# Routing weights spread by DMAs through DRAM, a fourth bank for experts' outputs, and a new order of first products and last sums

### Which function is being tuned?

```python
logits = jnp.einsum('bsd,ed->bse', tgt, Wr) + br
top_v, top_i = jax.lax.top_k(logits, 2)
top_w = jax.nn.softmax(top_v, axis=-1)
router_w = jnp.sum(jax.nn.one_hot(top_i, n_exp) * top_w[..., None], axis=-2)
h = jax.nn.relu(jnp.einsum('bsd,efd->bsef', tgt, W1) + b1)
o = jnp.einsum('bsef,edf->bsed', h, W2) + b2
tgt2 = jnp.einsum('bsed,bse->bsd', o, router_w)
return _layer_norm(tgt + tgt2, gamma, beta)
```

### What was edited?

The routing weights stay in plain fp32 (no high and low part). They are turned on TensorE as before, copied to `wT`, stored to a DRAM tensor, and read back by four DMAs that repeat rows over all 128 partitions: expert 0, expert 1, experts 2 and 3, experts 4 to 7. The selecting matrix, its products and ScalarE's copies are gone. Experts' outputs rotate through four banks. The first hidden products take all the high operands of a pair of blocks first, and the low operand after them. `weigh_expert(5)` stands between the halves of the last split, one pair of sums moves into the last `expert_out`, and GpSimd's adds wait for other counts of `hl_sb`.

```diff
+ROUTES = [(0, 1), (1, 1), (2, 2), (4, 4)]
+    routes = nc.dram_tensor("routes", (E, S), F32, kind="Internal").ap()
-        wsel = sb("wsel", [128, E * 128], F32R)
-        wc = sb("wc", [128, 2, 2 * E], F32R)
-        wT = sb("wT", [128, S], F32R)
+        wc = sb("wc", [128, 2, E])
+        wT = sb("wT", [E, S])
-        OUT = [bank(n) for n in (0, 1, 7)]
+        OUT = [bank(n) for n in (0, 1, 7, 2)]
...
+            sp.wait_ge(s["wT_sb"], 1)
+            sp.dma_start(routes, wT[:]).then_inc(s["routes_out"], 16)
+            sp.wait_ge(s["routes_out"], 16)
+            for e, n in ROUTES:
+                sp.dma_start(wbc[:, e:e + n], routes[e:e + n].unsqueeze(0).to_broadcast([128, n, S])).then_inc(s[f"wbc_in{e}"], 16)
...
+            def first_hidden():
+                pe.wait_ge(s["x3h_sb"], 1)
...
+                for p in range(2):
+                    for f in (2 * p, 2 * p + 1):
+                        dst, w = KS[p][:, (f % 2) * S:(f % 2) * S + S], slice(f * 128, (f + 1) * 128)
+                        pe.matmul(dst, w1h[:, w], x3h[:], start=f % 2 == 0, stop=False, skip_group_check=True)
+                        pe.matmul(dst, w1l[:, w], x3h[:], start=False, stop=False, skip_group_check=True)
+                    if p == 0:
+                        pe.wait_ge(s["x3l_sb"], 1)
+                    for f in (2 * p, 2 * p + 1):
+                        dst, w = KS[p][:, (f % 2) * S:(f % 2) * S + S], slice(f * 128, (f + 1) * 128)
+                        pe.matmul(dst, w1h[:, w], x3l[:], start=False, stop=True, skip_group_check=True).then_inc(s["h_ps"], 1)
+            def add_turned(e):
+                pe.wait_ge(s["te_sb"], e + 1)
+                for qt in range(2):
+                    pe.matmul(Z[qt], half(te[e % 5], qt), ident, start=e == E - 3, stop=False, skip_group_check=True)
             def expert_out(e):
-                if e >= 3:
-                    pe.wait_ge(s["te_sb"], e - 2)
+                if e >= 4:
+                    pe.wait_ge(s["te_sb"], e - 3)
+                if e == 3:
+                    pe.wait_ge(s["wT_sb"], 1)
...
                 for f in range(FB):
+                    if (e, f) == (E - 1, 2):
+                        add_turned(E - 3)
...
-            hidden(0)
+            first_hidden()
-                if 2 <= e <= E // 2 + 1:
...
-                    for k in range(2):
-                        g = 2 * (e - 2) + k
-                        last = pe.matmul(bank(2, k * S), wsel[:, g * 128:g * 128 + 128], wT[:], start=True, stop=True)
-                    last.then_inc(s["wbc_ps"], 1)
                 expert_out(e)
-            for e in (E - 3, E - 2):
...
+            add_turned(E - 2)
...
-                if e - 3 < E // 2:
-                    copy(wbc[:, 2 * e - 6:2 * e - 4].rearrange("p e q -> p (e q)"), bank(2, 0, 512), "wbc_ps", e - 2, "wbc_sb")
...
-                done(dve.tensor_tensor(rw[:], rsel[:, :, 0], rsel[:, :, 1], ALU.add))
-                settle()
-                done(dve.tensor_copy(wc[:, :, 0:E], rw[:]))
-                settle()
-                dve.tensor_tensor(wc[:, :, E:2 * E], rw[:], wc[:, :, 0:E].bitcast(F32), ALU.subtract).then_inc(s["weights_sb"], 1)
+                dve.tensor_tensor(wc[:], rsel[:, :, 0], rsel[:, :, 1], ALU.add).then_inc(s["weights_sb"], 1)
...
-                dve.wait_ge(s["wbc_sb"], e // 2 + 1)
+                dve.wait_ge(s[f"wbc_in{routes_of(e)}"], 16)
...
-            for e in range(2, E):
-                if e == E - 1:
-                    weigh_expert(e - 3)
-                split(e)
-                if 3 <= e < E - 1:
-                    weigh_expert(e - 3)
-            for e in range(E - 3, E):
-                weigh_expert(e)
+            for e in range(2, E - 1):
+                split(e)
+                if 3 <= e <= 5:
+                    weigh_expert(e - 3)
+                if e >= 5:
+                    weigh_expert(e - 2)
+            split(E - 1, (0,))
+            weigh_expert(5)
+            split(E - 1, (1,))
+            weigh_expert(6)
+            weigh_expert(7)
...
             for e in range(E - 3):
-                if e == 3:
-                    pool.wait_ge(s["hl_sb"], 2 * E)
+                pool.wait_ge(s["hl_sb"], (10, 12, 12, 14, 16)[e])
```

More of the change, by code:

```diff
@@ L65, with routes_of @@
 WIDTH = {(0, 1): 64 + 128, (0, 0): 128, (1, 1): S, (1, 0): S}
+ROUTES = [(0, 1), (1, 1), (2, 2), (4, 4)]
+def routes_of(e):
+    return max(first for first, _ in ROUTES if first <= e)
 def kbank(p):
@@ L165, in program @@
         x3T, x3h, x3l = ctxT, hi["k"], lo["k"]
-        lg, rw = (sb(n, [128, 2, E]) for n in ("lg", "rw"))
+        lg = sb("lg", [128, 2, E])
         chosen, rsel = (sb(n, [128, 2, 2, E]) for n in ("chosen", "rsel"))
@@ L447, in _ @@
             KS = [BK[:, 3 + n] for n in range(4)]
+            def first_hidden():
+                pe.wait_ge(s["x3h_sb"], 1)
+                pe.wait_ge(s["w1h_sb"], 4)
+                pe.wait_ge(s["w1l_sb"], 4)
+                for p in range(2):
[8 more added lines that the diff above has]
+                        pe.matmul(dst, w1h[:, w], x3l[:], start=False, stop=True, skip_group_check=True).then_inc(s["h_ps"], 1)
             def hidden(e, fs=range(FB)):
@@ L457, in hidden @@
                     dst, w = KS[2 * (e % 2) + f // 2][:, (f % 2) * S:(f % 2) * S + S], slice((FB * e + f) * 128, (FB * e + f + 1) * 128)
[L458 to L461, removed]
                     pe.matmul(dst, w1h[:, w], x3h[:], start=True, stop=False)
                     pe.matmul(dst, w1l[:, w], x3h[:], start=False, stop=False)
-                    if e * FB + f == 0:
-                        pe.wait_ge(s["x3l_sb"], 1)
                     pe.matmul(dst, w1h[:, w], x3l[:], start=False, stop=True).then_inc(s["h_ps"], 1)
+            def add_turned(e):
+                pe.wait_ge(s["te_sb"], e + 1)
+                for qt in range(2):
+                    pe.matmul(Z[qt], half(te[e % 5], qt), ident, start=e == E - 3, stop=False, skip_group_check=True)
             def expert_out(e):
-                if e >= 3:
-                    pe.wait_ge(s["te_sb"], e - 2)
+                if e >= 4:
+                    pe.wait_ge(s["te_sb"], e - 3)
+                if e == 3:
+                    pe.wait_ge(s["wT_sb"], 1)
                 if e % 2 == 0:
@@ L476, in expert_out @@
                     pe.wait_ge(s["x3l_sb"], 1)
-                dst = OUT[e % 3]
+                dst = OUT[e % 4]
                 for f in range(FB):
                     w = slice((FB * e + f) * 128, (FB * e + f + 1) * 128)
+                    if (e, f) == (E - 1, 2):
+                        add_turned(E - 3)
                     if f % 2 == 0:
@@ L648, in _ @@
                     for qt in range(2):
-                        last = pe.transpose(BK[0:2 * E, 2, qt * 128:qt * 128 + 128], wc[:, qt].bitcast(F32), ident)
+                        last = pe.transpose(BK[0:E, 2, qt * 128:qt * 128 + 128], wc[:, qt], ident)
                     last.then_inc(s["wT_ps"], 1)
@@ L653, in _ @@
                     hidden(e + 1)
-                if 2 <= e <= E // 2 + 1:
[L655 to L659, removed]
-                    for k in range(2):
-                        g = 2 * (e - 2) + k
-                        last = pe.matmul(bank(2, k * S), wsel[:, g * 128:g * 128 + 128], wT[:], start=True, stop=True)
-                    last.then_inc(s["wbc_ps"], 1)
                 expert_out(e)
-            for e in (E - 3, E - 2):
-                pe.wait_ge(s["te_sb"], e + 1)
-                for qt in range(2):
-                    pe.matmul(Z[qt], half(te[e % 5], qt), ident, start=e == E - 3, stop=False)
+            add_turned(E - 2)
             pe.wait_ge(s["acc_sb"], E - 3)
             for qt in range(2):
-                pe.matmul(Z[qt], half(acc, qt), ident, start=False, stop=False)
+                pe.matmul(Z[qt], half(acc, qt), ident, start=False, stop=False, skip_group_check=True)
             for qt in range(2):
                 pe.wait_ge(s["te_sb"], E + qt)
-                pe.matmul(Z[qt], half(te[(E - 1) % 5], qt), ident, start=False, stop=True).then_inc(s["zT_ps"], 1)
+                pe.matmul(Z[qt], half(te[(E - 1) % 5], qt), ident, start=False, stop=True, skip_group_check=True).then_inc(s["zT_ps"], 1)
         @block.scalar
@@ L815, in _ @@
             relu(2)
-            act.wait_ge(s["wT_blank"], 1)
-            copy(wT[0:2 * E], BK[0:2 * E, 2, 0:S], "wT_ps", 1, "wT_sb")
+            copy(wT[:], BK[0:E, 2, 0:S], "wT_ps", 1, "wT_sb")
             for e in range(3, E):
                 relu(e)
-                if e - 3 < E // 2:
-                    copy(wbc[:, 2 * e - 6:2 * e - 4].rearrange("p e q -> p (e q)"), bank(2, 0, 512), "wbc_ps", e - 2, "wbc_sb")
         @block.vector
@@ L970, in router_weights, with split @@
                 settle()
-                done(dve.tensor_tensor(rw[:], rsel[:, :, 0], rsel[:, :, 1], ALU.add))
-                settle()
-                done(dve.tensor_copy(wc[:, :, 0:E], rw[:]))
```

(13 more changed lines are left out.)

### What did one profiled run look like?

The page is one execution under the profiler, slowest core; times in us unless marked ns, Lnnn a source line. Parts: engine busy times, 40 slices in busy tenths (PEclk is TensorE's granted clock), DMA queues, the critical chain, the costliest instruction groups (busy, mean ns, idle before and its releaser), DMA issues. The chain is left out here.

```text
span 97.7 us, 2388 instructions; the slowest of 8 cores (96.8 to 97.7 us)
## 1 busy us (share of the span) xinstructions
PE 88.9 (91%) x928; PEld 78.7 (80%) x928; DVE 63.4 (65%) x176; ACT 57.2 (59%) x133; POOL 45.0 (46%) x71
## 2 busy tenths in 40 slices
PE   5999999999999869899999998989999999999920
PEld 5997988888877657788878885869999999998910
DVE  5732447999448965439987424432899788798570
ACT  3225355987124929257899471217985998886000
POOL 4799899994000242059999991050000033200520
PEclk9999999999999999999999999999999999999995
DMA  1989999995000000000000000000000000000001
GB/s 39 216 243 299 291 326 330 336 352 215 13 3 7 3 0 0 0 0 0 0 7 0 7 0 0 0 0 0 7 0 0 0 0 0 7 3 0 0 0 54
DMA packets 2671, 6.74 MB, mean 69 GB/s; under 512 B 719, under 2 KB 1616, under 8 KB 2276
## 3 DMA queue, kind: packets, MB, share of 16 engines
q1 hardware_dynamic: 2308, 6.32, 21.0%
q10 hardware_dynamic: 288, 0.19, 0.9%
q0 software_dynamic: 64, 0.08, 0.4%
HBM read 6.46 MB, written 0.13 MB: 67 GB/s over the span
## 5 line engine op out<-in xcount | busy, mean ns | idle before, releaser
L272 PE MATMUL BK<-zeros 128*128 128x256 f32 x104 | 20.0, 329 | 2.5 <-DVE zeros L1002 1.2
L866 DVE TENSOR_REDUCE mxs<-BK 128x2 fp32r<-128x512 f32 (+1 forms) x28 | 17.6, 685 | 5.2 <-PE BK L332 2.9
L272 PEld LDWEIGHTS BK<-zeros 128*128 128x128 f32 x104 | 16.1, 220 | 3.5 <-DVE zeros L1002 1.2
L709 ACT ACTIVATE P<-BK 128x512 f32<-128x512 f32 (+1 forms) x28 | 14.3, 580 | 3.6 <-PE BK L378 3.6
L730 ACT ACTIVATE P<-BK,late 128x256 f32<-128x256 f32 x32 | 12.6, 481 | 1.6 <-PE BK L466 1.6
L989 DVE TENSOR_TENSOR stacks_sb<-P,stacks_sb 128x512 fp32r<-128x512 f32 x16 | 10.9, 692 | 1.6 <-ACT stacks_sb L736 1.0
L1115 POOL TENSOR_TENSOR w1l<-w1raw,w1h 128x1024 fp32r<-128x1024 f32 x4 | 9.4, 2376 | 3.4 <-DVE lo_q L852 3.4
L482 PE MATMUL BK<-stacks_sb,w2h 128*128 128x256 f32 x32 | 9.5, 298 | 0.1
L357 PE MATMUL BK<-stacks_sb 32*128 32x128 f32 (+1 forms) x112 | 9.5, 282 | 0.1
L1115 POOL TENSOR_TENSOR w2l<-w2raw,w2h 128x1024 fp32r<-128x1024 f32 x4 | 9.4, 2386 | 0.0
L462 PE MATMUL BK<-hi_k,w1h 128*128 128x256 f32 x32 | 9.1, 285 | 0.1
(11 more groups left out here) (221 smaller groups left out, 204.3 us busy)
## 6 DMA issues: line engine op xcount, KB each, us to landing
w1raw<-in_w SPq DMA_DIRECT2D x2, 1024.0 KB, 10.7
w2raw<-in_w SPq DMA_DIRECT2D x1, 2048.0 KB, 17.7
late<-in_late SPq DMA_DIRECT2D x1, 472.0 KB, 5.8
wkv<-in_kv SPq DMA_DIRECT2D x1, 320.0 KB, 8.8
wqo<-in_qo SPq DMA_DIRECT2D x1, 320.0 KB, 9.3
wkv<-in_kv SPq DMA_DIRECT2D x1, 256.0 KB, 4.5
wqo<-in_qo SPq DMA_DIRECT2D x1, 256.0 KB, 5.0
cin<-in_ctx ACTq DMA_DIRECT2D x1, 128.0 KB, 3.1
```

The costliest lines, as they stand in the source:

```text
L272: pe.matmul(dst, zeros[:, 0:128], zeros[:], start=start, stop=True, skip_group_check=True)
L709: act.activation(P[:, at:at + len(ts) * w], bank(kbank(2 * n + j), 0, len(ts) * w), ACT.Exp, scale=SCALE).then_inc(s["exp_sb"], 1)
L866: dve.tensor_reduce(mxs[l][:, q, at:at + len(ts)], BK[:, QBANKS[l][n][j]].rearrange("p (h k) -> p h k", k=keys), AX, ALU.max).then_inc(s[" ...
```

### How long did it take before?

| | |
|---|---|
| median of 3 runs | 99.65 us (99.6 to 99.66) |
| profiled execution, its own time | 99.52 us |
| its span on the slowest core | 97.7 us (all cores 96.8 to 97.7) |
| mean granted TensorE clock of that core | 0.988 of full speed |
| busy: TensorE, VectorE, ScalarE, GpSimd | 91%, 65%, 59%, 46% of the span |
| last layer's products begin | 65.66 us into the span |
| store of the output issued | 95.29 us |

### What did the forecast say?

TensorE was taken to bound the changed stretch, about 72 to 87.7 us. Gains of 1.05, some 0.2 and 0.3 us sum to 1.55 us, against 0.1 to 0.2 us for the DRAM trip: likeliest 98.25 us, between 97.8 and 99.2.

### Did it help?

Slower: a run takes 2.3% more time than it did.

The kernel became slower: 101.95 us (101.6 to 102.3) against 99.66 us in the same runs, a ratio of 1.023 with a 95% interval of 1.019 to 1.027. The interval lies clear of no change and on both sides of 2 per cent. Medians are over all executions of a kernel, and the ratio leaves out those more than 1.5% above its fastest, here one of 101.52 us of the kernel before. The forecast was 98.25 us, between 97.8 and 99.2.

The account below looks back on a forecast made before the run.

Parts of the forecast that it names:

- Removed products and idle time on TensorE: TensorE, experts and head: removing eight spreading products saves 1.05 us; four products instead of two before the low operand, some 0.2 us.
- The tail: At the accumulator's sum: GpSimd's adds start earlier and one pair of sums moves ahead of expert 7's second half, 0.3 us gained.
- The store of the turned weights to DRAM: After the turned weights are ready at about 75.2 us: their store to DRAM lands in 1.6 us.
- The load of the first row: After the store: load of 128 KB takes 2 to 2.4 us unloaded, row there at about 79.2 us (79.8 with 2.9).
- What a late row costs: VectorE waits at its first weighing, expert 4's split behind it, then catches up by expert 7; 0.1 to 0.2 us counted.
- the slower case: Both transfers take 3 us or more, row after 81.3 us, VectorE's 2 us lag reaches TensorE: about 100.0 us; slower 0.10.
- The limit of 79.5 us: TensorE wants expert 4's split's first half at about 81.1 us, 1.5 us after landing; landings to about 79.5 cost nothing.

### Why was the prediction wrong?

**The main cause.** The kernel went from 99.66 to 101.95 us because the routing row that all 128 partitions read arrives 3.0 to 4.9 us after its load is issued, at 79.6 to 81.5 us into the span, while VectorE stands still in front of it with expert 4's split behind. With the rows loaded early and everything else of the change kept, the kernel took 98.25 us: the wait for the rows costs 3.7 us, the rest gains 1.4. Some 1.2 of the 3.7 us are a fall of TensorE's clock, seen behind the wait on the slowest core.

**Removed products and idle time on TensorE: right, a little small.** The forecast took 1.05 us for the eight spreading products and 0.2 us for four instead of two products during the wait for the low operand. With the rows loaded early, the first activation of the experts starts 1.44 us after the start of the high operand's copy (65.03 to 66.47) instead of 1.66 (65.22 to 66.88): 0.22 us. From there to expert 7's first activation it is 19.0 us (66.47 to 85.47) instead of 20.2 to 20.5 (five cores of the kernel before), that is 1.2 to 1.5 us less. Not all of it is the removed products: on core 1 products followed each other every 0.118 us before and every 0.114 us with the rows early, and why, no run here shows. The kernel before, core 1:

```profile
65.22 0.39 ACT L682 ACTIVATE hi_k<-BK 128x256 fp32r<-128x256 f32 x1 [3.18 <-PE BK L439]
...
66.88 1.57 ACT L730 ACTIVATE P<-BK,late 128x256 f32<-128x256 f32 x4 [0.40 <-PE BK L466]
...
87.34 1.58 ACT L730 ACTIVATE P<-BK,late 128x256 f32<-128x256 f32 x4 [0.27 <-PE BK L466]
...
93.16 0.52 DVE L830 BATCH_NORM_STATS2 stats_lnm<-BK 128x6 f32<-128x128 f32 x2 [1.04 <-PE BK L676]
```

**The tail: 0.3 us forecast, 0.1 found.** The forecast took 0.3 us for sums moved ahead of the last expert's second half and for GpSimd's earlier adds. From expert 7's first activation to the last layer norm's first step the kernel takes 5.73 us with the rows early (85.47 to 91.20) and 5.82 before (87.34 to 93.16). The wait for GpSimd's sums is gone, but one of its adds now runs beside VectorE's copy of expert 7's high half, which takes 0.75 us instead of 0.43, and TensorE waits 0.49 us there.

**The store of the turned weights to DRAM: right, a little large.** 1.6 us were reckoned, and 1.3 to 1.4 us passed from its issue to that of the first load.

**The load of the first row: the step that failed.** It was estimated at 2 to 2.4 us, with 2.9 as the bound (by which the row is due at 79.7 us, not 79.8), from the load of the input. That load brings each partition its own row. Such a load in the same place took 2.0 to 2.8 us, and the kernel 98.88 us. The load that repeats one row took 3.0 to 4.9 us; holding back the three loads behind it gave 3.0 to 4.4 us and 101.03 us. Repeating a row of the input instead of the stored one gave 2.9 to 4.2 us in the one traced execution, while its four times, 99.63 to 103.76 us, lie too far apart to add to that. So the estimate came from a transfer of another kind. It was short by 0.6 to 2.9 us, and the slack it had counted on was 0.3 us. What makes the repeated row slow stays open: with its load alone on the queue the DMA engines moved 32 to 80 GB/s in its last microseconds, at a busy share of up to 0.90 on one core and of 0.10 to 0.19 on another; the load of own rows moved 164 GB/s in the microsecond of most of its bytes. The Trainium skill, "DMA: Bandwidth & Descriptors", section "Anatomy of one DMA — SWDGE (gpsimd) path", fits about 2.0 us and the bytes at 436 GB/s for one DMA on GpSimd's path; for 128 KB this is an estimate of 2.3 us. The load with own rows, on SyncE's queue, lies near it; the repeated row doesn't, and there the measurement decides.

**What a late row costs: the mechanism was named, its price too low.** The forecast let VectorE catch up by expert 7 and put the slower case at 100.0 us for a row after 81.3 us. Catching up did not happen: on the six cores whose clock did not fall the end came 17.2 to 17.3 us after the weighing's start, from 79.6 to 81.5 us, so every late 0.1 us is 0.1 us at the end. Of these the latest, with its weighing at 81.46 us, had a span of 98.7 us, which with the 1.8 us that an execution takes beyond its span is 100.5 us. The limit of 79.5 us, up to which a landing was to cost nothing, was too late as well. It lies 4.3 us behind the moment when the turned weights are ready, reckoned at 75.2 us. With the rows loaded early the cores ended 20.9 to 21.1 us after the store's issue. Where a repeated row of the input let the weighing start 4.3 us after that issue, on two cores, they ended after 21.6 us, some 0.6 us later. And from the weighing's start to TensorE's next product it was 1.7 us, not the 1.5 reckoned.

**The clock: no term of the forecast.** On two of 8 cores the gap of 2.1 us in TensorE's work was followed by a granted clock of 0.50 for some 3 us, and they ended 18.4 to 18.5 us after the weighing's start: 1.2 us more, on the cores that set the time. That the gap brings the fall is likely and not shown: a core with a gap of 2.26 us kept its clock, and one execution of the kernel before, of 101.34 us, also had a core at a mean of 0.983.

**The order on VectorE decides what a late row costs.** Moving expert 0's weighing behind expert 4's split, with loads as slow as before, took the kernel to 98.84 us, which is 0.8 us faster than the kernel before and 3.1 us faster than the changed one.

The forecast gave a slower kernel 1 chance in 10. Its own sum had the row due at 79.2 us with 79.5 as the limit. A margin of 0.3 us is small beside the spread of the landing, which differed by 1.9 us between the 8 cores of one execution, and the slowest core sets the time.

### What carries over to other kernels?

When a value comes back through a DMA, put its first use in an in-order engine behind all work that another engine needs, and take the landing from a transfer of the same kind: a row repeated over the partitions is not a tile of the same bytes. With several cores, reckon with the slowest core's landing, not with a typical one. A wait that leaves a gap in TensorE's work may be paid twice, once as the gap and once at half clock, as on two of the three cores here with a gap of over 2 us.

### What did the runs show of the hardware?

- A load of 128 KB that gives each partition its own 1 KB took 2.0 to 2.8 us from issue to landing; one that reads the same 1 KB 128 times took 2.9 to 4.9 us from issue to first use, and differed by up to 1.9 us between the cores of one execution.
- A gap of 2.07 to 2.10 us on TensorE was followed by the lower of its two clock levels on two cores, one of 2.26 us on a third core was not.
- VectorE's copy of 128x512 took 0.75 us while an add of GpSimd ran, 0.43 us without.
